# Adaptive-LayerNorm differential attention: VectorE's work in the order of a list scheduler, and GpSimd's split of queries and keys taken out from behind VectorE's blocks

## The diff under test

Every task of VectorE becomes an entry of one list per batch, made by `order_of`: it keeps a clock with an estimated cost of each task, places reads, sums and evacuations at their slots, and fills the time between with tasks from a list `later` (each with a slot at which it is due, an earliest clock and a cost). A shared block is cut into seven parts of one operation each, and the two halves of a norm (statistics, application) are separate tasks. GpSimd walks the same list: it takes its powers and its splits (`a_split_parts`) in the list's order, and the wait on `d_done` ahead of a split is gone. In TensorE's schedule the step of kind "e" with index 2 opens at least 8 slots after the step before it was closed, in place of 3. The lines left out give the functions of the norms one argument fewer and drop `follow`.

```diff
     SPARE = 3
     APART = 3
     LONG = 6
+    NORMED = 8
+    THREE, TWO, OVER, EARLY = 1335, 910, 500, 6
     ROOM_THREE, ROOM_TWO, LEAD_THREE, LEAD_TWO, GROUP, PIECE = 1008, 583, 606, 181, 998, 430
     VW = 32
     PARTS = 2
@@ -241,16 +243,6 @@
     D_BANKS = [bank_id(k, u, j) for k in range(ALL_SEGS) for places in d_places(k) for u, j in places]
     D_ORDER = {n: i for i, n in enumerate(D_BANKS)}
 
-    WORK_AT = {}
-    for k in range(ALL_SEGS):
-        reads = [slot_of(n) for places in d_places(k) for n in [bank_id(k, u, j) for u, j in places]]
-        at = []
-        if SHARED[k] == 1:
-            at = [reads[1], reads[1] + 2, reads[1] + 4]
-        elif SHARED[k] == 2:
-            at = [reads[1], reads[2], reads[3], reads[3] + 2, reads[3] + 4, reads[3] + 6]
-        for i, s in enumerate(at):
-            WORK_AT.setdefault(s, []).append((k, i // 3, i % 3))
     assert D_BANKS == sorted(D_BANKS) and len({slot_of(n) for n in D_BANKS}) == len(D_BANKS)
 
...
             rest = bool(made) and g % NB == 0
             while queue and (last or lead >= PIECE or pressed and not done and not mixed):
                 opens = queue[0][0] == "m" or queue[0][3] == 0
-                if opens and s < closed + APART and not last:
+                if opens and s < closed + (NORMED if queue[0][0] == "e" and queue[0][2] == 2 else APART) and not last:
                     break
...
+    SHARE_COST = (695, 1230, 695, 1225, 1225, 1225, 1225)
+    STARTS = [0]
+    for s in range(ALL_SLOTS):
+        STARTS.append(STARTS[-1] + (TWO if any(n in D_ORDER for n in slot_banks(s)) else THREE))
+
+    def evacuation(s, kind, i):
+        return 815 if kind == "a" and i < 2 or kind == "e" and i in (2, 3) else 850 if kind == "m" else 700
+
+    def first_slot(kind, job, i, start):
+        return next((s for s in range(start, ALL_SLOTS) if any(step == (kind, job, i, 0) for step in STEPS_AT[s])), ALL_SLOTS)
+
+    def order_of(b):
+
+        order, later, clock, before = [], [], 0, b * BATCH_UNITS - 1
+
+        def put(entry, cost):
+            nonlocal clock
+            order.append(entry)
+            clock += cost
+            if entry[0] == "sums" and (entry[1] % 2 or entry[1] == ALL_SEGS - 2):
+                later.append((slot_of((entry[1] + 1) * SEG_BANKS) + 12, clock + 3300, 900, ("norms", entry[1])))
+            elif entry[0] == "read" and D_ORDER[entry[1]] % 2:
+                share = D_ORDER[entry[1]] // 2
+                due = GROUP_SLOT.get(next(g for g in range(entry[1] // SEG_BANKS * NB, ALL_SEGS * NB) if entry[1] in group_banks(g)), ALL_SLOTS)
+                later.extend((due, 0, SHARE_COST[part], ("share", share, part)) for part in range(7))
+            elif entry[0] == "evacuate" and entry[1] == "a" and 2 <= entry[3] < 6:
+                later.append((ALL_SLOTS, 0, 1400 if entry[3] < 4 else 2040, ("bounds", entry[2], entry[3] - 2)))
+            elif entry[0] == "evacuate" and entry[1] == "e" and entry[3] == 1:
+                due = first_slot("e", entry[2], 2, entry[4])
+                later.append((due - EARLY, 0, 2300, ("e_stats", entry[2])))
+            elif entry[0] == "e_stats":
+                due = first_slot("e", entry[1], 2, 0)
+                later.append((due - 2, clock + 1300, 1400, ("e_apply", entry[1])))
+            elif entry[0] == "a_stats":
+                later.append((first_slot("a", entry[1], 0, 0), clock + 1300, 1400, ("a_apply", entry[1])))
+
+        def fill(until, slot):
+
+            while later:
+                later.sort(key=lambda task: task[0])
+                shares = [task for task in later if task[3][0] == "share"]
+                heads = [task for task in later if task not in shares or task is shares[0]]
+                ready = [task for task in heads if task[0] <= slot] or [task for task in heads if task[1] <= clock and clock + task[2] <= until + OVER]
+                if not ready:
+                    return
+                later.remove(ready[0])
+                put(ready[0][3], ready[0][2])
+
+        if b:
+            later.append((b * BATCH_SLOTS + 12, STARTS[b * BATCH_SLOTS] + 9000, 900, ("norms", b * GP * SEGS - 1)))
+        clock = STARTS[b * BATCH_SLOTS]
+
+        def flush_shares():
+
+            for task in sorted((task for task in later if task[3][0] == "share"), key=lambda task: task[3]):
+                later.remove(task)
+                put(task[3], task[2])
+
+        for s in range(b * BATCH_SLOTS, (b + 1) * BATCH_SLOTS):
+            unit, start = unit_of(s), STARTS[s]
+            body, u, seg, v = unit // BODY, unit % BODY, unit // NB, unit % NB
+            first, before = unit > before, unit
+            if first:
+                if u == M_TURN[0] - 18 and body % GP == GP - 1 and b < B - 1:
+                    fill(start, ALL_SLOTS)
+                    put(("means", b + 1), 3500)
+                if u == (8 if body == LATE - 2 else 2 * NB + 12) and (body % GP == 0 and b > 0 or body == LATE):
+                    later.append((s + 10, 0, 1250, ("gates", b - 1 if body % GP == 0 else b)))
+                if u == norm_at(body) and body + 1 < (B - 1) * GP:
+                    later.append((s + 12, 0, 2300, ("a_stats", body + 1 + NC)))
+                if halved(body, u) and v == 11:
+                    fill(start, ALL_SLOTS)
+                    put(("last_sums", 0), 3000)
+                if halved(body, u) and v == 13:
+                    put(("last_norms", 0), 1500)
+            for n in slot_banks(s):
+                if n in D_ORDER:
+                    fill(start - 300, s - 1)
+                    if D_ORDER[n] - 2 * SHARES[n // SEG_BANKS] < 2:
+                        flush_shares()
+                    clock = max(clock, start - 300)
+                    put(("read", n), 700)
+            at = start + 400 + (1000 if GROUPS_AT[s] else 0)
+            for g in GROUPS_AT[s]:
+                if g % NB == NB - 1 and g // NB % (GP * SEGS) < GP * SEGS - 1:
+                    fill(at, s)
+                    clock = max(clock, at)
+                    put(("sums", g // NB), 3370 if g // NB % 2 else 2270)
+            for p, step in enumerate(STEPS_AT[s]):
+                if step[3] == PIECES - 1:
+                    fill(at + 430 * (p + 1), s)
+                    clock = max(clock, at + 430 * (p + 1))
+                    put(("evacuate", *step[0:3], s), evacuation(s, step[0], step[2]))
+            fill(STARTS[s + 1], s)
+            clock = max(clock, start)
+        fill(0, ALL_SLOTS)
+        if b < B - 1:
+            order.append(("sums", (b + 1) * GP * SEGS - 1))
+        return order
 
     LAST_JOB = (B - 1) * NC
...
-                        if splits(body, s) and SHARED[body * SEGS + s]:
-                            pool.wait_ge(d_done, SHARES[body * SEGS + s + 1])
-                        for i in splits(body, s):
-                            a_split_parts(body + NC, i)
-                        if s == norm_at(body) // NB and body + 1 < (B - 1) * GP:
-                            a_power(body + 1 + NC)
-                        if b > 0 and s == 4:
-                            e_power(body - GP)
-                    elif gp < 2 and s in (1, 5):
-                        e_power((b - 1) * NC + 2 * gp + (s == 5))
-                    elif (body - LATE) * SEGS + s in (5, 9, 13):
-                        e_power(LAST_JOB + (body - LATE) * 2 + s // 4 - 1)
-                    if body == LATE - 2 and s == 0:
-
-                        pool.wait_ge(m_evacuated, B * M_STEPS)
-                        for tile in keys[2:]:
-                            nc.gpsimd.memset(tile.bitcast(F32), SQUARE_PAIR).then_inc(late_cleared, 1)
-                    k = body * SEGS + s
-                    if k % 2 and k < ALL_SEGS - 1 or k == ALL_SEGS - 2:
-                        rows = slice(0, P if k % 2 else 64)
-                        pool.wait_ge(seg_ms_done, k // 2 + 1)
+            for b in range(B):
+                if b == B - 1:
+
+                    pool.wait_ge(m_evacuated, B * M_STEPS)
+                    for tile in keys[2:]:
+                        nc.gpsimd.memset(tile.bitcast(F32), SQUARE_PAIR).then_inc(late_cleared, 1)
+                for what, *task in order_of(b):
+                    if what == "a_stats":
+                        a_power(task[0])
+                    elif what == "e_stats":
+                        e_power(task[0])
+                    elif what == "sums" and (task[0] % 2 and task[0] < ALL_SEGS - 1 or task[0] == ALL_SEGS - 2):
+                        rows = slice(0, P if task[0] % 2 else 64)
+                        pool.wait_ge(seg_ms_done, task[0] // 2 + 1)
                         nc.gpsimd.tensor_tensor(seg_rs[rows, :], seg_ms[rows, :], neg_half[rows, :], ALU.pow).then_inc(seg_rs_done, 1)
+                    elif what == "evacuate" and task[0] == "a" and 2 <= task[2] < 6:
+                        a_split_parts(task[1], task[2] - 2)
             for h in range(2):
...
```

(76 more changed lines are left out.)

## The computation

```python
h = _layernorm(x) * (1 + ca) + sa
q, k, v = h @ Wq.T, h @ Wk.T, h @ Wv.T          # 32 maps with 8 features each, v: 16 heads of 16
attn_w = softmax(q @ k.T * hd ** -0.5)          # per map
aw = attn_w[0] - lam * attn_w[1]                # per pair of maps
attn = rms_norm(aw @ v) * subln_w * (1 - LAMBDA_INIT)
x = x + ga * (attn @ Wo.T)
h = _layernorm(x) * (1 + cb) + sb
x = x + gb * (h @ (w_ternary * scale).T)
```

## The kernel as it stood

| what | before |
|---|---|
| median of 3 runs | 3668.73 us (3667.99 to 3670.83) |
| profiled execution, its own time | 3667.38 us |
| its span | 3665.6 us |
| ScalarE busy | 3540.2 us (97%) |
| TensorE busy | 3433.7 us (94%) |
| VectorE busy | 2586.7 us (71%) |
| GpSimd busy | 335.9 us (9%) |

### Its profile

The page is one execution under the profiler, slowest core; times in us unless marked ns, Lnnn a source line. Parts: engine busy times, 40 slices in busy tenths (PEclk is TensorE's granted clock), DMA queues, the critical chain, the costliest instruction groups (busy, mean ns, idle before and its releaser), DMA issues.

```text
span 3665.6 us, 76854 instructions
## 1 busy us (share of the span) xinstructions
PE 3433.7 (94%) x32302; PEld 801.0 (22%) x32302; DVE 2586.7 (71%) x3808; ACT 3540.2 (97%) x2808; POOL 335.9 (9%) x229
## 2 busy tenths in 40 slices
PE   8999999999899999999999999999999999989998
PEld 5212111122122222222222222222221222211222
DVE  6687878764567686776367768677547787778876
ACT  5999999999999999999999999999999999999997
POOL 3010001010010100101001010100100000000001
PEclk9999999999999999999999999999999999999999
DMA  6111110111110111110111101111103011000000
GB/s 193 27 32 39 31 30 21 34 37 33 38 40 22 43 40 39 49 36 20 36 47 49 36 20 36 42 45 36 42 18 74 24 35 36 11 22 16 20 22 26
DMA packets 103702, 136.90 MB, mean 37 GB/s; under 512 B 9917, under 2 KB 88717, under 8 KB 103341
## 3 DMA queue, kind: packets, MB, share of 16 engines
q1 hardware_dynamic: 102524, 131.01, 12.6%
q10 hardware_dynamic: 816, 0.79, 0.1%
HBM read 72.50 MB, written 59.19 MB: 36 GB/s over the span
## 4 chain that ended last, share of the span: by engine, by line
ACT 57%; issue 17%; PE 15%; DVE 9%; POOL 1%; DMA 0%; SPq 0%; ACTq 0%; DVEq 0%; POOLq 0%
ACT probs L1052 57%; PE ps L1197 8%; PE ps L1169 4%; PE ps L1084 2%; POOL seg_rs L978 1%; PE ps L1092 1%; DVE d_y L1547 1%; DVE wmod_sb L1558 1%; DVE wmod_sb L1557 1%; DVE wmod_sb L1553 1%; DVE wmod_sb L1552 1%; DVE wmod_sb L1540 0%; DVE seg_t L1622 0%; DVE stats L1395 0%; DVE gates L1548 0%
## 5 line engine op out<-in xcount | busy, mean ns | idle before, releaser
L1052 ACT ACTIVATE probs<-ps 128x1536 f32<-128x1536 f32 (+1 forms) x2732 | 3503.1, 1644 | 70.0 <-PE ps L1169 69.3
L1197 PE MATMUL ps<-probs,values 128*32 128x512 f32 x14600 | 2062.7, 610 | 13.3 <-DVE seg_t L1622 11.9
L1169 PE MATMUL ps<-queries,keys 25*128 25x512 f16 x7680 | 1009.1, 387 | 172.9 <-ACT probs L1052 132.3
L1169 PEld LDWEIGHTS ps<-queries,keys 25*128 25x128 f16 x7680 | 250.8, 91 | 1973.9 <-ACT probs L1052 1823.8
L1197 PEld LDWEIGHTS ps<-probs,values 128*32 128x32 f32 x14600 | 300.8, 108 | 430.2 <-issue 408.7
L1622 DVE STREAM_TRANSPOSE seg_t<-ps 128x512 f32<-128x512 f32 x127 | 91.0, 717 | 369.4 <-PE ps L1197 369.4
L1540 DVE TENSOR_SCALAR d_y<-ps 128x512 f32<-128x512 f32 x240 | 164.1, 684 | 215.1 <-PE ps L1169 204.4
L978 POOL TENSOR_TENSOR seg_rs<-seg_ms,neg_half 128x16 f32<-128x16 f32 x64 | 185.7, 2901 | 1302.9 <-DVE seg_ms L1635 1302.9
L1553 DVE SCALAR_TENSOR_TENSOR wmod_sb<-wmod_sb 128x1024 f32<-128x1024 f32 x204 | 249.9, 1225 | 7.0
L1558 DVE SCALAR_TENSOR_TENSOR wmod_sb<-wmod_sb,gates 128x1024 f32<-128x1024 f32 x204 | 249.9, 1225 | 7.0
L1552 DVE SCALAR_TENSOR_TENSOR wmod_sb<-d_y 128x1024 f32<-128x1024 f32 x204 | 249.1, 1221 | 3.8
(11 more groups left out here) (181 smaller groups left out, 1745.6 us busy)
## 6 DMA issues: line engine op xcount, KB each, us to landing
v_scr<-a_v SPq DMA_DIRECT2D x16, 1024.0 KB, 5.6
values<-v_scr SPq DMA_DIRECT2D x29, 512.0 KB
queries<-q_scr SPq DMA_DIRECT2D x116, 96.0 KB
keys<-k_scr SPq DMA_DIRECT2D x116, 96.0 KB
e_x<-in_x_dram SPq DMA_DIRECT2D x18, 512.0 KB, 5.8
attn_scr<-seg_o SPq DMA_DIRECT2D x254, 32.0 KB
e_attn<-attn_scr SPq DMA_DIRECT2D x31, 256.0 KB, 3.6
out_dram<-e_y SPq DMA_DIRECT2D x15, 512.0 KB, 3.2
```

The lines of the kernel that those rows point to most:

```text
L1052: nc.scalar.activation(probs[:, s % PRING, at, :], ps[:, base + at.start:base + at.stop:at.step, :], ACT.Exp, scale=1.0 / SQUARE).then_inc ...
L1169: last = nc.tensor.matmul(ps[:, score_bank(n), :], keys[buf][at, u * P:(u + 1) * P], queries[buf][at, tc * CH:(tc + 1) * CH], start=True, ...
L1197: last = nc.tensor.matmul(pv[row:row + VW, :], values[buf][:, n % SEG_BANKS // HEADS, j // 2, :], probs_of(n), start=(i == 0), stop=(i == ...
```

## Forecast, written ahead of the run

ScalarE's exponentials were taken to bound the attention, with 69.3 us idle between them; half of TensorE's 55.1 us of waits for VectorE, about 28 us, comes off: 3668.7 - 28 = 3641 us, range 3618 to 3672.

## Measured

Run time went down by 1.6%.

The changed kernel took 3613.28 us (median of 4 runs, 3610.28 to 3613.85) against 3669.78 us for the kernel before in the same set of runs: a ratio of 0.9844, with a 95% interval of 0.9827 to 0.9861. The profiled execution took 3613.04 us.

What follows compares the result with a forecast made beforehand.

Steps and rivals of the forecast that it cites:

- The bound: In the attention's slots, ScalarE's exponentials (3503.1 us) bound the kernel; at most the 69.3 us idle between them can return.
- I take half of it, about 28 us, off the path: Of TensorE's 55.1 us of waits for VectorE, half was to leave the path: 3668.7 - 28 = 3641 us.
- 55.1 us of TensorE's waits for VectorE: TensorE's waits: 19.3 and 16.5 us for shared-bank reads, 15.1 for the transpose, 4.2 for normed tokens.
- The eight slots: Ahead of step 2 in TensorE's schedule: eight slots take the wait on normed tokens, 4.2 us in its longest single wait.
- the last of its reasons: In VectorE's new order, the second half of a layer norm is moved away from its first; no separate size.
- the wait of 15.1 us "for the transpose": TensorE waited 15.1 us for VectorE's transpose that frees the segment's output bank, part of the 55.1 us.
- GpSimd's earlier split: On GpSimd, the earlier split removes 962.0 us of idle time that nothing on the path waits for; worth zero.
- The way to a slower kernel that the forecast feared most: VectorE list's estimated clock drifts; 128 transposes each 0.3 us later add 38 us: 3707 us; chance of slower 0.17.

## Looking back

### Why the prediction had the right direction and half of the size

**The bound held.** That ScalarE's exponentials bound the attention, so that only the 69.3 us of idle time in front of them could be won, was right: this idle time fell by 53.3 us to 16.0, and the span by 54.4 us.

**The mis-sized term was "I take half of it, about 28 us, off the path".** It halved 55.1 us of TensorE's waits for VectorE, for two reasons. One reason was that some of the waits would stay. They went from 55.1 to 14.1 us, so three quarters left. The other was that not all of a wait reaches ScalarE. It was the other way round: a wait cost more than its length. In the place that was looked at, TensorE waited 2.40 us, its granted clock fell from 2.4 to 1.2 GHz 0.8 us behind the wait, its products ran late for some us more, and ScalarE idled 3.36 us. With 16 transposes of the changed kernel made later by four added reductions each, 30.2 us of added waits cost 38.4 us. The change took away 41 us of those waits and 53 us of ScalarE's idle time, again 1.3 to one. The clock fell to 1.2 GHz in 15 places before (72 us in all, the start left out) and in two after (14 us). The 55.1 us itself was a little short: for normed tokens it took the longest wait, 4.2 us, of a row that has 7.8 us in all; by totals it would be 58.7 us, far too little more to explain the miss.

That price is no constant. Taken over all rows of TensorE's waits for VectorE, it was 1.7 with the norm in one piece in the changed kernel (33.5 us of waits more, 55.8 us of time), 1.8 with only the application put off in the kernel before (17.9 us of waits less, 31.5 us of time), and 0.7 with three slots of room in place of eight in the changed kernel (9.7 us of waits more, 7.0 us of time); with the norm moved whole in the kernel before the waits rose by 6.5 us and the time did not clearly change. How much of the price is the clock was not tried by itself.

**The main cause is where the halves of the output's layer norm stand in VectorE's order.** In the kernel before, statistics, a wait of 1.1 us for GpSimd's power and the application were one piece of about 4.5 us, ahead of a segment's transpose; ten of the 15 falls of the clock followed it, with 33 us of ScalarE's idle time. In the kernel before with only the application put off past transposes and near reads, and 8 slots of room, the time fell to 3641.0 us, by 31.5 us of the 56.5. The eight slots are part of this and were not tried alone; with them and the norm moved as a whole, to between a segment's sums and the next read, there was no gain (3673.1 us). In the changed kernel with the norm in one piece again right behind the evacuation, all of the gain went (3669.1 us), partly by a wait for ends of blocks that the kernel before had hardly had. The forecast did name the norm's two halves, but as the last of its reasons; the wait of 15.1 us "for the transpose" was not traced back to them, though the timeline of before shows the norm straight ahead of it.

**The eight slots** ahead of the step that needs the normed tokens do take TensorE's wait for them, as forecast: with three slots the changed kernel took 3620.3 us, 7 us more.

**GpSimd's earlier split** was worth zero, as forecast: with GpSimd's old order of work put back the changed kernel took 3612.4 us, against 3613.3.

**The way to a slower kernel that the forecast feared most**, transposes late because the list's estimated clock drifts against the chip, did not come: waits for the transpose fell from 15.1 to 1.1 us.

What is read from traces and was not tried alone is the rest, from 3641 to 3613 us. Three falls of the clock early in the trace of before (206, 373 and 431 us) have bounds of queries and keys or a lump of a block ahead of a shared read; the longest wait for a read (5.5 us, with a fall at 3217 us) stood behind gate weights for which VectorE waited on a DMA. All four falls are still there when only the application is put off, and none is after the change. VectorE's wait for GpSimd's power behind the sums fell from 94.1 to 11.8 us as well. How much belongs to each, and how much to blocks cut into single operations, stays open.

### What to carry to other kernels

Where an engine behind TensorE is the bound, a stall of TensorE can cost more than its length, here 0.7 to 1.8 us for each us: look at the granted clock behind it, and count the places, not only the sum. Before moving a late instruction of VectorE, find what stands ahead of it in VectorE's order. Set a task that waits for another engine apart in two, with the work that others wait for in between; 31.5 us came with this and the eight slots. Moving the piece whole to the next gap only moved the wait, here from 15 us at the transposes to 26 us more at the reads.

### What the runs showed of the hardware that was not expected

GpSimd's cast of a split (128 x 512, f32 to f16) took 612 ns in all 48 places when it ran behind VectorE's blocks, and 895 ns in the mean (607 to 1537) in the changed kernel, where it runs beside them; with GpSimd's old order of work put back it took 661 ns. The Trainium skill (page "SBUF — State Buffer", section "SBUF: two separate sides") says that GpSimd and VectorE share one pair of ports, which an instruction of GpSimd, or one of VectorE with two SBUF inputs or in a two-port mode, holds to its end while the other is blocked. The trace of the changed kernel agrees: 19 casts beside no operation of VectorE, a reduction or a read of a score bank took 607 to 611 ns, and the other 29, which began while VectorE was in one of the block's operations or in the sign split of the bounds (`q_sign`), all ended 0.47 us after that operation, as if they had begun only then. It cost nothing here, since nothing waits for the cast, but VectorE's busy time rose by 12.2 us in the changed kernel and by 2.6 us with the old order put back.
